# Message passing on one core: laps in pairs with double buffers, update steps two groups apart, one ScalarE table load

## What was changed

The loops over laps run in pairs, and each lap knows its parity `par`. `own_x`, its list and `slot_idx` get two buffers, one for each parity: the columns of a lap are copied into one buffer during the whole lap before, from one list loaded whole, and the gather indices of the next lap are loaded in one DMA at k = 2, once all groups of the lap before have been added. `OWN_K` goes from 5 to 4. The steps of a chunk are spread over two laps, each two groups behind the step that it waits for (m3 to center and square aside). One Sqrt is run on ScalarE at the start, ahead of its first Copy. The number of gathers, copies, matmuls and update steps of the laps stays.

```diff
-slot_idx = sb("slot_idx", [P, UNROLL * TPG], i32)
+slot_idx = sb("slot_idx", [P, 2, UNROLL * TPG], i32)
-own_late = sb("own_late", [1, OWN_LATE], i32)
-own_early = sb("own_early", [1, OWN - OWN_LATE], i32)
-own_x = sb("own_x", [D, OWN])
+own_list = sb("own_list", [1, 2, OWN], i32)
+own_x = sb("own_x", [D, 2, OWN])
...
+def fetch_own_list(sp, lap, par):
+    sp.dma_start(own_list[0:1, par, :], own_dram[ds(lap + 1, 1), :]).then_inc(s_own_list, 16)
 def load_own(sp, k, lap, par):
+    if k == OWN_K + 1 and not (isinstance(lap, int) and lap == ITERS - 1):
+        if not (isinstance(lap, int) and lap == 0):
+            sp.wait_ge(s_own_dve, lap * UNROLL)
+            sp.wait_ge(s_own_act, lap * UNROLL)
+        fetch_own_list(sp, lap + 1, 1 - par)
...
 def next_indices(sp, k, lap, par):
-    if k % HALF != HALF - 1 or isinstance(lap, int) and lap == (ITERS - 1 if k == UNROLL - 1 else 0):
+    if k != 2 or isinstance(lap, int) and lap == ITERS - 1:
         return
-    half, ahead = (0, 1) if k == UNROLL - 1 else (1, 0)
-    for slot in range(half * HALF, (half + 1) * HALF):
-        sp.wait_ge(s_gathered[slot], gathered_of(slot, lap + ahead - 1))
-    w = HALF * TPG
-    sp.dma_start(slot_idx[:, half * w:(half + 1) * w],
-                 src_all[:, ds((lap + ahead) * 2 * w + half * w, w)]).then_inc(s_idx[half], 16)
+    wait(sp, s_pre, lap * UNROLL)
+    w = UNROLL * TPG
+    sp.dma_start(slot_idx[:, 1 - par, :], src_all[:, ds((lap + 1) * w, w)]).then_inc(s_idx, 16)
...
 def laps(eng, lap, open_update, finish, chunk):
-    lap(0, None)
-    with eng.Fori(1, UPD_LAP) as i:
-        lap(i, None)
+    lap(0, 0, None)
+    lap(1, 1, None)
+    with eng.Fori(1, UPD_LAP // 2) as i:
+        lap(i * 2, 0, None)
+        lap(i * 2 + 1, 1, None)
...
     with eng.If(behind < 1):
-        with eng.Fori(UPD_LAP, ITERS - 1) as i:
-            lap(i, i - UPD_LAP)
-        lap(ITERS - 1, CHUNKS - TAIL - 1)
+        for i in range(UPD_LAP, UPD_LAP + 2):
+            lap(i, i % 2, i - UPD_LAP)
+        with eng.Fori(UPD_LAP // 2 + 1, (ITERS - 1) // 2) as i:
+            lap(i * 2, 0, i * 2 - UPD_LAP)
+            lap(i * 2 + 1, 1, i * 2 + 1 - UPD_LAP)
+        lap(ITERS - 1, 0, CHUNKS - TAIL - 1)
+        finish(CHUNKS - TAIL - 1)
         chunk([CHUNKS - 2, CHUNKS - 1])
...
 # SyncE, in each group
-load_own(sp, k, i)
-next_indices(sp, k, i)
+next_indices(sp, k, i, par)
+load_own(sp, k, i, par)
...
 # ScalarE: ahead of act_src_table()
+act.wait_ge(s_const, 1)
+act.activation(stat[:, 0, 0:1], eps[:, :], ACT.Sqrt)
...
 # ScalarE, in each group
-if c is not None and k == 6:
-    act_square(c)
 own_listed(act, k, i)
 if exists(g + 1):
     copy_oh(g + 1, (k + 1) % UNROLL)
-if c is not None and k == 6:
-    act_deviation(c)
 if exists(g):
     relu(g, k, i)
-own_columns_act(k, i)
-if c is not None and k == 3:
+own_columns_act(k, i, par)
+if before(c) and k == 0:
+    act_square(c - 1)
+elif before(c) and k == 2:
+    act_deviation(c - 1)
+elif before(c) and k == 4:
+    act_store(c - 1)
+elif c is not None and k == 5:
     act_relu(c)
-if c is not None and k == 6:
-    act_store(c)
...
 # VectorE, after the column copies of each group
-if c is not None:
-    if k == 1:
-        dve_c2(c)
-    elif k == 2:
-        dve_stack(c)
-    elif k == 5:
-        dve_center(c)
-    elif k == 6:
-        dve_variance(c)
-        dve_normalize(c)
+if before(c) and k == 1:
+    dve_variance(c - 1)
+elif before(c) and k == 3:
+    dve_normalize(c - 1)
+if c is not None and k == 1:
+    dve_c2(c)
+elif c is not None and k == 3:
+    dve_stack(c)
+elif c is not None and k == 7:
+    dve_center(c)
...
 # TensorE, ahead of the matmuls of each group
 if c is not None:
-    if k == 2:
+    if k == 3:
         pe_m1(c)
-    elif k == 3:
+    elif k == 5:
         pe_m2(c)
-    elif k == 5:
+    elif k == 7:
         pe_m3(c)
```

More of the change, by code:

```diff
@@ L14 @@
 UNROLL = 8
-HALF = UNROLL // 2
 GROUPS = -(-N_EDGES // (GE * UNROLL)) * UNROLL
@@ L40 @@
 TSTEPS = -(-BLOCKS // TB)
-OWN_K = 5
+OWN_K = 4
 OWN_TILES = 2
@@ L46 @@
 OWN_DVE = 16
-OWN_LATE = (UNROLL - OWN_K) * OWN_N
 XPARTS = 8
@@ L53 @@
 assert WIN + DE == P and EDGES == TILES * P and GROWS * GPP == GROUPS and CHUNKS % TAIL == 1
-assert (ITERS - 1) * UNROLL < G_END <= GROUPS and 2 * GPP == UNROLL
+assert UPD_LAP % 2 == 0 and ITERS % 2 == 1 and (ITERS - 1) * UNROLL < G_END <= GROUPS and 2 * GPP == UNROLL
 def build(nc, x_rows, x_t, src_first, src_all, src_own, dst_groups, dst_tiles, edge_t,
@@ L86, in build @@
         lag_dram = dram("window_lag", (GROUPS,))
-        own_dram = dram("own_columns", (ITERS, OWN), i32)
+        own_dram = dram("own_columns", (ITERS + 1, OWN), i32)
         agg_dram = dram("agg_rows", (AGG_ROWS, AGG_W))
@@ L144, in build @@
         dst_g_real = resid[0:GROWS, GPP * GE:2 * GPP * GE]
-        own_i = resid[0:ITERS, 3 * GPP * GE:3 * GPP * GE + OWN].bitcast(i32)
+        own_i = resid[0:ITERS + 1, 3 * GPP * GE:3 * GPP * GE + OWN].bitcast(i32)
         base_all = resid[:, 2 * GPP * GE:2 * GPP * GE + GROUPS]
@@ L185, in build @@
         s_own_4 = sem("s_own_4")
-        s_own_late = sem("s_own_late")
-        s_own_early = sem("s_own_early")
+        s_own_list = sem("s_own_list")
         s_own_dve = sem("s_own_dve")
@@ L200, in build @@
         s_edge = [sem(f"s_edge{i}") for i in range(RING)]
-        s_idx = [sem(f"s_idx{n}") for n in range(2)]
+        s_idx = sem("s_idx")
         s_opened = sem("s_opened")
@@ L261, in load_own @@
+        def load_own(sp, k, lap, par):
+            if k == OWN_K + 1 and not (isinstance(lap, int) and lap == ITERS - 1):
                 if not (isinstance(lap, int) and lap == 0):
-                    sp.wait_ge(s_own_dve, (lap - 1) * UNROLL + UNROLL - OWN_K)
-                    sp.wait_ge(s_own_act, (lap - 1) * UNROLL + UNROLL - OWN_K)
-                sp.dma_start(own_late[:, :], own_dram[ds(lap + 1, 1), 0:OWN_LATE]).then_inc(s_own_late, 16)
+                    sp.wait_ge(s_own_dve, lap * UNROLL)
+                    sp.wait_ge(s_own_act, lap * UNROLL)
+                fetch_own_list(sp, lap + 1, 1 - par)
@@ L266, in own_listed @@
         def own_listed(eng, k, lap):
[L268 to L284, removed]
+            if k == 0:
+                eng.wait_ge(s_own_list, (lap + 1) * 16)
@@ L285, in own_columns @@
+        def own_columns(eng, et, k, lap, par, a, b, copy, s_done):
+            if isinstance(lap, int) and lap == ITERS - 1:
+                return
+            at = k * OWN_N
             offsets = nc.values_load_multi_w_load_instructions(
-                row[0:1, at + a:at + b], engines=(et,), min_val=0, max_val=4 * (N_NODES - 1),
+                own_list[0:1, par, at + a:at + b], engines=(et,), min_val=0, max_val=4 * (N_NODES - 1),
                 skip_runtime_bounds_check_because="four times the number of a node")[1]
@@ L288, in own_columns @@
             for n, offset in enumerate(offsets):
-                c = step * OWN_N + a + n
-                done = copy(own_x[:, c:c + 1].bitcast(u8), xc[0:D, :].bitcast(u8)[:, ds(offset, 4)])
+                c = at + a + n
+                done = copy(own_x[:, 1 - par, c:c + 1].bitcast(u8), xc[0:D, :].bitcast(u8)[:, ds(offset, 4)])
             done.then_inc(s_done, 1)
-        def own_columns_dve(k, lap):
-            own_columns(nc.vector, ET.DVE, k, lap, 0, OWN_DVE, nc.vector.tensor_copy, s_own_dve)
@@ L297, in own_columns_act, with own_columns_dve @@
-        def own_columns_act(k, lap):
+        def own_columns_dve(k, lap, par):
+            own_columns(nc.vector, ET.DVE, k, lap, par, 0, OWN_DVE, nc.vector.tensor_copy, s_own_dve)
+        def own_columns_act(k, lap, par):
             def copy(to, of):
                 return nc.scalar.activation(to, of, ACT.Copy)
[L301 to L307, removed]
+            own_columns(nc.scalar, ET.Activation, k, lap, par, OWN_DVE, OWN_N, copy, s_own_act)
@@ L308, in gather @@
+        def gather(pool, g, k, lap, par, tiles=TPG):
+            if k == 0 and not (isinstance(lap, int) and lap == 0):
+                pool.wait_ge(s_idx, lap * 16)
             wait(pool, s_pre, g - UNROLL + 1)
@@ L313, in gather @@
                     out=ag[:, k, j * DH:(j + 1) * DH], out_offset=None, in_=src_table,
-                    in_offset=bass.IndirectOffsetOnAxis(ap=slot_idx[:, c:c + 1], axis=0),
+                    in_offset=bass.IndirectOffsetOnAxis(ap=slot_idx[:, par, c:c + 1], axis=0),
                 ).then_inc(s_gathered[k], 16)
@@ L338, in transpose_oh, with hidden @@
             last.then_inc(s_oht_mm, 1)
-        def hidden(pe, g, k, lap):
+        def hidden(pe, g, k, lap, par):
             q, r = k % 2, k % RING
@@ L356, in hidden @@
                     last = nc.tensor.matmul(ps_h[q][:, j * DH:(j + 1) * DH],
-                                            own_x[:, (j - own) * P:(j - own + 1) * P],
+                                            own_x[:, par, (j - own) * P:(j - own + 1) * P],
```

(130 more changed lines are left out.)

## What the kernel has to compute

```python
h   = relu(concat(x[src], x[dst], edge) @ mW1 + mb1)     # 200000 x 128
msg = h @ mW2 + mb2                                      # 200000 x 64
agg = segment_sum(msg, dst, 12500)                       # 12500 x 64
y   = relu(concat(x, agg) @ uW1 + ub1) @ uW2 + ub2       # 12500 x 64
out = layernorm(x + y)                                   # over the 64 features, eps 1e-5
```

## Where the time went without the edit

| | |
|---|---|
| median of 3 | 2077.49 us (2075.89 to 2080.76) |
| profiled execution: its own time, its span | 2080.34 us, 2078.6 us |
| busy over the span | PE 1452.0, DVE 1428.5, ACT 1202.2, POOL 1407.3 us |
| gathers (L312, POOL) | x1467, 1400.7 us busy |
| column copies (L290 DVE, L300 ACT) | x6144 each, 682.9 and 634.1 us busy |
| ScalarE table loads from 1200 to 2000 us | 18 ahead of L814 and 18 ahead of L382, 1283 ns each |

### One profiled run, no edit

One profiled execution on the slowest core, in us unless ns is written; L12 is line 12 of the kernel. 1 busy time (PEld: TensorE's weight loads), 2 busy tenths in 40 slices (PEclk: granted clock), 3 DMA queues, 4 the chain that ended last, 5 costly groups with the idle time before them and its releaser, 6 DMA issues. The chain is left out here.

```text
span 2078.6 us, 61063 instructions
## 1 busy us (share of the span) xinstructions
PE 1452.0 (70%) x10272; PEld 1305.0 (63%) x10272; DVE 1428.5 (69%) x7986; ACT 1202.2 (58%) x7120; POOL 1407.3 (68%) x1480
## 2 busy tenths in 40 slices
PE   6866677667666776676667767767767767677765
PEld 5766666566666666666666666666656666566664
DVE  3677677677776777777776667676666676666765
ACT  3366566566565655665656556556556566556563
POOL 1677777777777777777777666666666666666661
PEclk8898888787888888888887778777777777778777
DMA  9833332333333333333322222222222222222221
GB/s 217 231 86 83 82 84 81 80 86 81 82 81 83 85 81 81 85 82 82 79 76 76 69 67 66 69 70 73 66 68 65 70 72 69 68 64 66 72 70 28
DMA packets 179217, 170.23 MB, mean 82 GB/s; under 512 B 78164, under 2 KB 142090, under 8 KB 178842
## 3 DMA queue, kind: packets, MB, share of 16 engines
q0 software_dynamic: 46944, 96.24, 17.8%
q1 hardware_dynamic: 118298, 64.35, 11.4%
q10 hardware_dynamic: 13698, 7.28, 1.7%
HBM read 151.34 MB, written 16.36 MB: 81 GB/s over the span
## 5 line engine op out<-in xcount | busy, mean ns | idle before, releaser
L312 POOL DMA_INDIRECT ag<-src_table,slot_idx x1467 | 1400.7, 955 | 629.4 <-issue 420.2
L290 DVE COPY own_x<-xc 64x4 uint8 x6144 | 682.9, 193 | 131.8 <-issue 124.1
L300 ACT ACTIVATE own_x<-xc 64x4 uint8 x6144 | 634.1, 190 | 183.2 <-issue 182.3
L350 PE MATMUL bank<-picked,picks 128*128 128x128 f32 x3128 | 586.5, 342 | 62.5 <-ACT picks L382 40.0
L350 PEld LDWEIGHTS bank<-picked,picks 128*128 128x128 f32 x3128 | 508.4, 244 | 91.4 <-issue 56.8
L367 PE MATMUL bank<-oh,hid 128*128 128x96 f32 x3128 | 518.2, 321 | 49.8 <-ACT hid L392 49.6
L367 PEld LDWEIGHTS bank<-oh,hid 128*128 128x128 f32 x3128 | 488.2, 238 | 68.6 <-ACT hid L392 59.1
L414 DVE TENSOR_TENSOR hid<-bank,ag 128x512 f32<-128x512 f32 (+1 forms) x391 | 257.4, 658 | 297.2 <-issue 161.1
L382 ACT ACTIVATE picks<-bank 96x512 f32<-96x512 f32 x391 | 230.6, 590 | 225.7 <-PE bank L336 127.3
L392 ACT ACTIVATE hid<-hid 128x512 f32<-128x512 f32 x343 | 215.1, 627 | 241.4 <-DVE hid L414 238.9
L336 PE MATMUL bank<-ident_bf,oh 128*96 128x128 bf16 x1564 | 192.2, 258 | 227.4 <-DVE oh L400 227.2
(11 more groups left out here) (63 smaller groups left out, 446.2 us busy)
## 6 DMA issues: line engine op xcount, KB each, us to landing
picks<-edge_t SPq DMA_DIRECT2D x391, 64.0 KB
ag<-src_table,slot_idx POOLq DMA_INDIRECT x1467
picked<-dst_table SPq DMA_DIRECT2D x391, 48.0 KB
src_table<-ag SPq DMA_DIRECT2D x25, 256.0 KB, 4.1
dst_table<-picks SPq DMA_DIRECT2D x17, 256.0 KB, 4.5
xc<-x_t ACTq DMA_DIRECT2D x8, 400.0 KB, 15.6
resid<-x_rows SPq DMA_DIRECT2D x24, 128.0 KB
out<-resid ACTq DMA_DIRECT2D x24, 128.0 KB
```

The source lines that it names most:

```text
L290: done = copy(own_x[:, c:c + 1].bitcast(u8), xc[0:D, :].bitcast(u8)[:, ds(offset, 4)])
L300: return nc.scalar.activation(to, of, ACT.Copy)
L312: pool.indirect_dma_start(out=ag[:, k, j * DH:(j + 1) * DH], out_offset=None, in_=src_table, in_offset=bass.IndirectOffsetOnAxis(ap=slot_i ...
L350: last = nc.tensor.matmul(ps_h[q][:, j * DH:(j + 1) * DH], picks[:, r, j * P:(j + 1) * P], picked[:, r, :], start=True, stop=j < own)
```

## Timing with the edit

Faster: a run takes 6.8% less time than it did.

| | before | after |
|---|---|---|
| median | 2077.05 us (2075.89 to 2080.76) | 1937.23 us (1935.51 to 1938.77) |
| ratio, 95% interval | | 0.9324 [0.9308, 0.934] |
| profiled span | 2078.6 us | 1937.0 us |
| gathers start, last one starts | 56.7, 2036.6 us | 55.9, 1911.7 us |
| table loads of ScalarE | 45 | 1 |

The forecast was 1952 us, from 1920 to 1992. In the kernel after, L298 is the gather (L312 before), L322 the transposes of the one-hot (L336), L336 `hidden` (L350), L353 `aggregate` (L367), L738 m1 (L745), L744 m2 (L751).

The account below looks back on a forecast made before the run. GpSimd's gathers bound laps without updates, the chain of groups those with updates. 23 laps saving 5.4 us each (124 us), about 2 us lost at the end and a few gained in first laps gave 1952 us, range 1920 to 1992.

Parts of the forecast that it names:

- The steps that it named as the cause: Laps with updates: TensorE stands still 3.1 us a lap ahead of m2, 3.0 ahead of m1, 1.4 ahead of own columns.
- What bounds the laps without updates: GpSimd's 30 gathers of 1.25 us each, about 37.5 us a lap, which the change leaves alone.
- The "few us" expected from these first laps: In the 26 laps without updates, new buffers and pairs buy at most a few us.
- The wait for indices is a symptom: With updates GpSimd waits about 7 us a lap for indices, which come late because the groups run late.
- The chain would drop below GpSimd's row: Laps with updates: nearly all 7.5 us of TensorE's waits go, leaving the chain about 37 us, under GpSimd's 37.5.
- 39 us a lap, with something given back by TensorE: Laps with updates: TensorE, busy 31.7 us a lap at clock 0.77, may near its limit; 23 laps save 5.4 us each.
- About 2 us more at the end: After the last lap: the update steps now finished there cost about 2 us.
- The sum: Whole kernel: 124 us saved in 23 laps, about 2 lost at the end, a few from first laps: about 1952 us.
- The table loads: ScalarE, laps with updates: 2.6 us a lap of table loads go along with TensorE's waits.
- The way to slower: SyncE's stop and doubled loop bodies cost 2 us in 48 laps, updates save 3 in 23: about 2105 us; slower 0.04.

## Afterwards

### Why the prediction was right, and which terms were off

The main cause of the measured 140 us is the place of the first update matmuls. In the kernel before, TensorE stopped about 3 us ahead of m1 and again ahead of m2 in every lap with updates, since VectorE's step that each needs (c2 and stack) stood only one group ahead of it; with two groups between them these stops are 1.2 us a lap together. Putting all update steps back into the kernel after costs 131 of the 140 us (2068.07 us); putting back only the half with m1, m2 and m3 costs 86% of that (2049.71 us), and TensorE waits 6.9 us a lap ahead of m1 and m2 again; moving the update steps and nothing else in the kernel before gives 1946.21 us, ratio 0.9365 beside 0.9324 of the whole change.

The forecast said that the change puts each step two groups behind the one it needs. Between the engines that is new for m1 and m2 alone: m3 was two groups behind relu before, stack and relu stay at the k of the matmul that they wait for, and the steps from square to store are one group apart. The steps that it named as the cause are the ones that moved apart.

**What bounds the laps without updates: right.** They were forecast to be GpSimd's, 30 gathers of 1.25 us. At 1056 us the kernel before had issued 794 gathers and the one after 790. The "few us" expected from these first laps did not come: the six kernels measured with pairs of laps and double column buffers, the one after among them, had issued 788 to 790 gathers by then, and the two without them 794 and 797, so these parts cost about 5 us there.

**The wait for indices is a symptom: right.** It was 147.2 us before and is gone after. With the single buffer and its old refill put back, the time stays at 1939.83 us; with two buffers of indices but the update steps put back, GpSimd waits 118.7 us for free slots of `ag`, its wait under another name. GpSimd runs ahead of the groups, and its wait named whichever limit it met first, not what made the groups late.

**The chain would drop below GpSimd's row: right, and by more than the sum said.** It was put at about 37 us a lap, just under the 37.5 us of the gathers. That is 44.4 less the 7.5 us of TensorE's waits; the 2.6 us of table loads were named beside them but are not in it, and with them the same subtraction gives 34.3. With one gather left out of each lap, and its rows with it, the laps with updates took 36.3 us and GpSimd still did not wait, so the chain takes 36.3 us at most; how far below it lies was not measured.

**39 us a lap, with something given back by TensorE: off.** From one m1 to the next a lap with updates took 44.4 us before and 37.9 us after, 6.5 us less where 5.4 were forecast. The lap stops at GpSimd's 30 gathers of 1.27 us and nothing was given back. The forecast took TensorE's 31.7 busy us a lap as work that would stay; it fell to 27.6 us, at a granted clock of 0.84 in place of 0.77. In the kernel before, slow matmuls stood behind waits: eight matmuls of `hidden` took 2.02 us behind a 2.96 us wait, at a granted clock of 0.50, and 1.11 us two groups on, at 1.00. How much of this belongs to the waits ahead of m1 and m2 is open: with those two waits brought back alone, at 6.9 us a lap, TensorE was busy only about 29 us a lap at 0.81, so those two waits bring back only the smaller part of it, and what held the rest was not separated. The Trainium skill, "TensorE: Matmul & The Clock Gate", Part 1, has two states of this clock, 1.2 and 2.4 GHz, with idleness leading to the lower; the granted clocks of 0.50 and 1.00 around the same eight matmuls agree with that.

**About 2 us more at the end: not seen.** From the end of the last gather to the end of the kernel it was 41.0 us and is 24.3 us (each span less the start of the last gather and its 0.95 us). Before, GpSimd was done well ahead of the late groups; after, the groups follow the gathers closely. The steps that now stand behind the last lap are inside the 24.3 us, and no run has their cost alone.

**The sum: part of the agreement is luck.** Between 1056 us and the end of the last gather the kernel before took 981.6 us and the one after 856.7, which is 125 us, beside the 124 forecast for the laps; another 17 us come at the end and make the 142 us between the two spans. But GpSimd runs ahead of the groups, so some of what the laps gain appears only behind the last gather. Counted from m1 to m1 the laps gain 22 times 6.5 us, 143 us. The gain of a lap was forecast 1.1 us too small, and the few us of the first laps that did not come took some of that back.

**The table loads: counted, but not worth their length.** The forecast named 2.6 us a lap of them as going from the chain, though its 37 us do not contain them. The kernel before with only the steps moved still shows 42 of the loads beyond the first and takes 9 us more than the change, far less than their 54 us; column buffers and pairs are in those 9 us too, and how they share them was not separated. The trace has 1283 ns for each load; the Trainium skill, "ScalarE: Activation LUTs", section "What ACT_TABLE_LOAD costs", has the same 1283 ns.

**The way to slower did not happen.** It supposed that SyncE's new stop and the doubled loop bodies would cost 2 us in each lap. In the laps without updates nothing was lost beyond 4 of 794 gathers, about 5 us in 26 laps.

### What to carry to other kernels

When several engines run fixed in-order streams, look at how many groups a step stands behind its producer on another engine: with all update steps put back, m1 and m2 one group behind theirs, a lap took about 6 us longer than with two groups (44.0 us against 37.9 from one m1 to the next). More than two were not tried. Before enlarging the buffer that a run-ahead engine waits for, ask why its consumers are late: indices were GpSimd's largest wait behind its own gaps (147.2 us), and going back to one buffer of them changed the kernel after by 0.1%, within the intervals. And in a forecast don't take an engine's busy time as fixed work when its clock is below full: TensorE's fell from 32.0 to 27.6 us a lap for the same matmuls, as the granted clock rose from 0.77 to 0.84.

### What the runs showed of the hardware that was not expected

VectorE stands still where a loop of laps goes back to its start. These are its one-hots from 720 us on with the longest idle time before them, in the kernel before and then in the one after:

```profile
751.69 0.56 DVE L400 TENSOR_TENSOR oh<-iota,rel 128x384 f32<-128x384 f32 x1 [4.51 <-issue]
788.95 0.56 DVE L400 TENSOR_TENSOR oh<-iota,rel 128x384 f32<-128x384 f32 x1 [4.14 <-issue]
```

```profile
752.29 0.56 DVE L386 TENSOR_TENSOR oh<-iota,rel 128x384 f32<-128x384 f32 x1 [4.09 <-issue]
827.97 0.56 DVE L386 TENSOR_TENSOR oh<-iota,rel 128x384 f32<-128x384 f32 x1 [3.99 <-issue]
```

They are 37.3 us apart, one lap, and 75.7 us apart, two laps: the pairs halve them. None costs time in these laps, since GpSimd's row goes on. The loading of window bases into registers falls there too, but it is the smaller part: the kernel after loads them also between the two laps of a pair, where its loop does not go back, and VectorE's idle time is then 0.86 us:

```profile
787.28 0.56 DVE L386 TENSOR_TENSOR oh<-iota,rel 128x384 f32<-128x384 f32 x1 [0.86 <-issue]
```

So about 3 us belong to the return of the loop. In the laps with updates VectorE stands 4.9 to 5.3 us at each return in the kernel after, 3.6 to 4.0 us with only the update steps moved, but only 1.1 to 1.3 us in the kernel before; why so little there is open. The Trainium skill, "Runtime: NRT & Kernel Launch", section "Instruction fetch mechanics", says that a taken branch to a target outside the instructions at hand must fetch them by DMA before it can go on, which fits the spacing; no run here shows the fetch itself.

The other point is the number of table loads: 45 in the kernel before, 43 with only the update steps moved, 2 in the kernel after without its Sqrt at the start, and 1 with it.
